# Latent attention and gated FFN: the value product of a block takes all parts of its four steps but the last

## What was changed

`value_pieces` lays the `nk` matmuls of each block over a list of parts ("spots"). The last spot of the list is dropped, so that a block's matmuls lie in 6, 7, 4 and 3 spots where they lay in 7, 8, 5 and 4, for b % 4 = 0, 1, 2, 3. The first spot of a block stays, and `put_out` follows the last matmul. Matmuls in each spot, worked out from the code:

| b % 4 | steps (n % 16) | before | after |
|---|---|---|---|
| 0 | 7 to 10 | 0 1 0 1 0 1 1 | 0 1 1 0 1 1 - |
| 1 | 11 to 14 | 1 1 1 1 1 1 1 1 | 1 1 1 1 1 1 2 - |
| 2 | 15 to 2 | 2 2 3 2 3 | 3 3 3 3 - |
| 3 | 3 to 6 | 4 4 4 4 | 5 5 6 - |

```diff
--- before.py
+++ after.py
@@ -429,7 +429,7 @@
     at = {}
     for b in range(NS // 4):
         nk = 4 * (b % 4) + 4
-        spots = [(n, p) for n in range(4 * b + 7, 4 * b + 11) for p in range(parts_of(n))]
+        spots = [(n, p) for n in range(4 * b + 7, 4 * b + 11) for p in range(parts_of(n))][:-1]
         for k, spot in enumerate(spots):
             at[spot] = (b, nk * k // len(spots), nk * (k + 1) // len(spots))
     return at
```

## The computation

```python
xn = layernorm(x)                                   # x: [8, 2048, 2048], one sequence a core
q_a = rmsnorm(xn @ w_q_a, q_a_ln_w)                 # 1536 wide
q_nope, q_pe = split((q_a @ w_q_b).reshape(b, s, 16, 128 + 64))
ckv, k_pe = split(xn @ w_kv_a)                      # 512 and 64 wide
ckv = rmsnorm(ckv, kv_a_ln_w); q_pe, k_pe = rope(q_pe), rope(k_pe)
scores = (q_nope . (ckv @ w_uk) + q_pe . k_pe) * 192 ** -0.5    # 16 heads
attn = softmax(where(causal, scores, -inf))
y = sum over heads of (attn @ (ckv @ w_uv)) @ w_o
h = silu(xn @ w_gate) * (xn @ w_up)                 # 8192 wide
out = x + y + h @ w_down
```

## Where the time went without the edit

| what | before |
|---|---|
| time, median of 3 runs | 4284.03 us (4283.37 to 4365.87) |
| profiled execution, its own time | 4284.59 us |
| its span (slowest core) | 4283.0 us |
| spans of the eight cores | 4256.5 to 4283.0 us |
| mean granted TensorE clock | 0.974 to 0.980 |
| TensorE matmul busy, whole span | 3967.4 us (93%) |
| first and last matmul of the value product start at | 497.3 and 1381.2 us |

### Profiler output for the unedited kernel

How to read it: one execution, slowest core, us unless ns; L and a number is a source line. 1 busy time by engine, 2 the same in 40 slices (tenths; PEclk the granted TensorE clock), 3 DMA queues, 4 the chain that set the end, 5 groups by cost and what they waited for, 6 DMA issues and landing times.

```text
span 4283.0 us, 50545 instructions; the slowest of 8 cores (4256.5 to 4283.0 us)
## 1 busy us (share of the span) xinstructions
PE 3967.4 (93%) x18792; PEld 1831.9 (43%) x18792; DVE 1042.8 (24%) x2303; ACT 820.0 (19%) x1581; POOL 335.0 (8%) x548
## 2 busy tenths in 40 slices
PE   3599788888885899999999999999999999999999
PEld 1244344444442344444444444444444444444444
DVE  3421477777775001010100000001010101000000
ACT  2223466665664000000000000000000000000000
POOL 1110100000000000000000000000000000000000
PEclk9799999999997999999999999999999999999999
DMA  7311455555544544444446556744444444566664
GB/s 173 108 40 20 92 105 102 110 106 100 104 99 102 108 79 74 74 79 79 75 73 137 101 94 116 150 84 75 74 79 79 75 74 78 111 118 118 114 99 88
DMA packets 397022, 403.48 MB, mean 94 GB/s; under 512 B 298608, under 2 KB 317168, under 8 KB 393968
## 3 DMA queue, kind: packets, MB, share of 16 engines
q0 software_dynamic: 69408, 240.74, 34.6%
q1 hardware_dynamic: 327376, 159.50, 14.9%
HBM read 536.03 MB, written 33.55 MB: 133 GB/s over the span
## 4 chain that ended last, share of the span: by engine, by line
PE 67%; DMA 0%; issue 0%; DVE 0%; DVEq 0%; POOLq 0%
PE pb L876 41%; PE pb L898 26%; DMA w<-wgu 0%; DVE xo L929 0%; DVEq L928 0%; DVEq L927 0%; POOLq L766 0%
## 5 line engine op out<-in xcount | busy, mean ns | idle before, releaser
L876 PE MATMUL pb<-act_sb,w 128*128 128x512 bf16 x8192 | 1770.7, 379 | 22.4 <-DMA w<-wgu 22.4
L876 PEld LDWEIGHTS pb<-act_sb,w 128*128 128x128 bf16 x8192 | 802.0, 98 | 990.6 <-issue 25.6
L898 PE MATMUL pb<-w,h_sb 128*128 128x512 bf16 x4096 | 885.0, 379 | 0.0
L898 PEld LDWEIGHTS pb<-w,h_sb 128*128 128x128 bf16 x4096 | 400.8, 98 | 483.3
L924 DVE TENSOR_TENSOR h_sb<-sil,pb 128x512 bf16<-128x512 f32 x256 | 176.1, 688 | 1627.8 <-PE pb L876 1627.8
L913 ACT ACTIVATE sil<-pb 128x512 f32<-128x512 f32 x256 | 152.8, 597 | 2160.3 <-PE pb L876 2160.3
L739 ACT ACTIVATE p<-sc,ebias,smr 128x1024 bf16<-128x1024 f32 (+7 forms) x384 | 367.2, 956 | 307.5 <-DVE ebias L698 238.3
L695 DVE TENSOR_REDUCE mx<-sc 128x1 f32<-128x1024 f32 (+7 forms) x384 | 348.7, 908 | 68.8 <-PE sc L626 55.9
L929 DVE TENSOR_TENSOR xo<-pb,xo 128x512 f32<-128x512 f32 x64 | 44.2, 691 | 1061.0 <-PE pb L898 1061.0
L823 POOL DMA_DIRECT2D w<-wgu x256 | 135.7, 531 | 1776.0 <-PE pb L876 1558.7
L640 PE MATMUL po<-pT,v 128*128 128x512 bf16 (+3 forms) x640 | 189.1, 379 | 76.2 <-ACT o_st L749 59.5
(11 more groups left out here) (97 smaller groups left out, 1684.0 us busy)
## 6 DMA issues: line engine op xcount, KB each, us to landing
w<-wgu POOLq DMA_DIRECT2D x256, 512.0 KB, 6.2
w<-wdn POOLq DMA_DIRECT2D x128, 512.0 KB, 7.2
x_t<-x SPq DMA_DIRECT2D x16, 1024.0 KB, 6.6
xo<-x SPq DMA_DIRECT2D x64, 256.0 KB, 5.6
w<-wo POOLq DMA_DIRECT2D x32, 512.0 KB, 6.2
out<-xo SPq DMA_DIRECT2D x64, 256.0 KB, 6.8
xnt_scr<-xnT SPq DMA_DIRECT2D x4, 2048.0 KB, 12.9
o_scr<-o_st SPq DMA_DIRECT2D x64, 128.0 KB, 2.1
```

What stands on the lines that cost most here:

```text
L876: mm = e.matmul(PS[2 * s + kind][:, :], w_sb[w % NW][:, ec * 128:(ec + 1) * 128], act_sb[:, ec * 1024 + half * 512:ec * 1024 + half * 512 ...
L898: mm = e.matmul(PS[tt][:, :], src[:, k * 1024 + tt * 128:k * 1024 + (tt + 1) * 128], w_sb[w % NW][:, q * 512:(q + 1) * 512], start=(c == 0 ...
```

## Measured

Faster: a run takes 0.59% less time than it did.

The changed kernel takes 4258.96 us (median), against 4284.03 us before: 25 us less. The ratio of the two is 0.9941, with a 95% interval of 0.9918 to 0.9963. The profiled execution took 4258.41 us, and the spans of its cores are 4237.7 to 4256.9 us (4256.5 to 4283.0 us before). The mean granted clock is 0.975 to 0.979 (0.974 to 0.980 before), so over the whole span it explains nothing of the difference.

The account below looks back on a forecast made before the run. Within attention TensorE was taken as fullest (175 us of every 200, VectorE 155). Two places a head gave 16 times 1.7 to 2.6 us, 27 to 42 us, centre 33 us: 4251 us, range 4228 to 4276 us.

Parts of the forecast that it names:

- the wait for the accumulator's copy: First value matmul of a block waits for ScalarE's copy, 59.5 us in 31 waits; nearly all was to go.
- From block 1 to block 2: Where block 1 gives way to 2, VectorE nearly always busy: 1.68 us wait goes, 0.6 to 1.2 us a head gained.
- From block 2 to block 3: Where block 2 gives way to 3, TensorE sets the pace: 1.79 us wait goes, 1.1 to 1.4 us a head gained.
- their 0.49 us: Block 2 to 3: three matmuls, 0.49 us, move ahead of the rope fill, so its bank wait (18.7 us in all) grows.
- The other side: Slower case in attention: delayed scores and fill, held-up exponentials, each 1 us a head more than won; about 4290 us.
- five and six value matmuls in steps 3 to 5 delaying scores and fill: Steps 3 to 5: the fuller spots delay scores and fill behind them, costing 1 us a head more than is won.
- the early copy holding up exponentials: On ScalarE: the accumulator's copy, now earlier, holds up exponentials, costing 1 us a head more than is won.

## Looking back

### Why the prediction was right, and where its sum was off

The prediction said faster by less than 2%, 4251 us in a range of 4228 to 4276 us. The kernel took 4259.0 us. The range was wider than the sum of its terms: they came to 27 to 42 us, and the measured 25 us lie just under them.

**The main cause is the wait for the accumulator's copy, and it was named.** A head has 16 steps (0 to 15), one for each tile of 128 query rows, and four blocks (0 to 3) of 512 rows. The value product of a block is laid over parts ("spots") of four steps, and the change leaves out the last spot. Before, the first value matmul of a block waited 60 us in all for ScalarE to empty the one accumulator; with the last spot dropped this is 4.9 us. With the kernel before left as it was and only this wait taken away (ScalarE copying a constant tile) the time fell from 4284 to 4237 us. With the spot dropped only in the two blocks whose end nobody waited for, attention was as long as before (878.3 against 878.8 us, mean of eight cores), and the time was 4278 us (ratio 0.9978 to 1.0002). So the waits are the cause, and ending a block earlier is worth little or nothing by itself. The changed kernel gets 25 of those 46 us.

**From block 1 to block 2 the prediction counted 0.6 to 1.2 us a head, and took that gain as kept; this is the step that failed.** The place itself gave more. Between the mask matmuls (one in each step) of step 14 and of step 2 in the next head the changed kernel saves 21.4 us in 15 heads, 1.4 us a head. That is more than was counted, which went by VectorE's idle time of 0.61 us. But most of it is a loan. With the spot dropped in the block that ends here, and in no other, these steps brought 21.5 us and the next four cost 18.6 us; attention as a whole got 6.0 us shorter (mean of eight cores), 0.4 us a head, and the time fell by 11 us, 0.7 us a head.

**From block 2 to block 3 it counted 1.1 to 1.4 us a head, and the loan falls due there.** In the changed kernel this place gave only 5.3 / 15 = 0.35 us a head. By itself it was sized about right: with the spot dropped in the block that ends here, and in no other, the time fell by 19.3 us, 1.2 us a head. The prediction had a part of what comes back: the next rope fill, which computes the rotary part of the next heads' queries, waits for its bank, and value matmuls were moved away from in front of it. It charged that with their 0.49 us. The rope wait grew by 13.0 us over 14 heads (18.8 to 31.8 us), 0.9 us each. Two things add up there. TensorE comes to the bank earlier, because it no longer waits at block 2, and VectorE, which empties the bank, is no earlier by as much: with the second block's spot dropped alone, the rope wait grew by 9.1 us with nothing moved next to it. And fewer matmuls stand between the two rope fills, three for five; with the third block's spot dropped alone the wait grew by 5.4 us. With six there in the changed kernel the rope wait fell to 26.4 us and these steps from 179.2 to 171.6 us.

**TensorE's clock was left out of the sum.** Before the change, on core 5, TensorE waited 1.27 us for the rope bank and soon after 1.79 us for the copy, and was busy 1.38 of 4 us; the granted clock fell to 0.50. First TensorE's lines, then the stretches (stretch, busy us of matmuls, weight loads, VectorE, ScalarE, GpSimd, granted clock, DMA share, GB/s):

```profile
918.91 0.38 PE L622 MATMUL sc<-kT,qT 128*128 128x512 bf16 x1
919.12 0.38 PE L623 MATMUL sc<-kpe,qpe 128*128 128x512 bf16 x1
...
920.83 1.02 PE L586 MATMUL pj<-qaT,wqp 128*128 128x512 bf16 x4 [1.27 <-DVE rt L668]
923.64 1.86 PE L640 MATMUL po<-pT,v 128*128 128x512 bf16 x4 [1.79 <-ACT o_st L749]
925.30 0.63 PE L622 MATMUL sc<-kT,qT 128*128 128x512 bf16 x1
925.73 0.63 PE L623 MATMUL sc<-kpe,qpe 128*128 128x512 bf16 x1
```

```profile
920.00:924.00 4.00, 1.38 (x5) 0.46 (x6) 3.52 (x9) 1.65 (x4) 3.17 (x5) 0.83 0.28 63
924.00:928.00 4.00, 4.00 (x13) 1.64 (x12) 1.09 (x3) 0.46 (x2) 0.20 (x1) 0.50 1.01 139
```

The changed kernel, core 5, at the same place in the head: one wait of 2.18 us for the rope bank, and the clock falls again, for a shorter time:

```profile
912.00:916.00 4.00, 2.60 (x16) 1.22 (x14) 3.45 (x12) 1.29 (x5) 0.00 (x0) 1.00 0.93 223
916.00:920.00 4.00, 3.22 (x10) 1.15 (x11) 3.47 (x9) 1.23 (x3) 3.22 (x5) 0.76 0.28 61
920.00:924.00 4.00, 4.00 (x19) 1.88 (x18) 2.20 (x6) 1.39 (x4) 0.14 (x1) 0.81 0.92 150
```

And the kernel before without the copy wait, core 6, where the rope wait of 1.39 us stands alone:

```profile
912.00:916.00 4.00, 2.90 (x16) 1.46 (x17) 3.53 (x10) 1.40 (x4) 2.90 (x5) 1.00 0.56 95
916.00:920.00 4.00, 4.00 (x22) 1.92 (x20) 3.58 (x8) 1.71 (x4) 0.48 (x1) 1.00 1.02 176
```

0.50 is the lower of the two levels, 1.2 GHz, and 1.00 the upper, 2.4 GHz. At 0.50 the matmuls of 512 columns start 0.43 us apart (925.30 and 925.73 above); at 1.00 they start 0.21 us apart (918.91 and 919.12). The Trainium skill ("TensorE: Matmul & The Clock Gate", Part 1: The HAM clock gate) says that the array's clock is gated to the lower level when the engine has been idle and released by activity. This trace agrees on the two speeds; here the clock fell although the idle time was short and broken by matmuls.

How much of this there is can be summed from the traces: steps 2 to 6 of the first 15 heads, mean of cores 0, 2, 5 and 7, in us.

| kernel | all waits of TensorE | time at 0.50 | length of these steps |
|---|---|---|---|
| before | 47.0 | 42.7 | 184.5 |
| before, without the copy wait | 27.7 | 9.4 | 151.4 |
| last spot dropped in the second block alone | 54.4 | 69.1 | 203.1 |
| last spot dropped in the third block alone | 33.0 | 18.8 | 156.4 |
| last spot dropped in the first and fourth block alone | 46.9 | 15.4 | 182.2 |
| changed | 39.6 | 38.4 | 179.2 |
| changed, six matmuls ahead of the rope fill | 36.0 | 29.9 | 171.6 |

An estimate from these rows: if time at 0.50 costs half of itself, the waits and the clock together make these steps 36 us shorter with the copy wait taken away (33.1 measured), and 21 us longer with the spot dropped in the second block alone (18.6 measured). So in these steps the low clock is worth about as much as the waits. Without the copy wait both go together. The change took 7.4 us of waits here and left the time at 0.50 nearly as it was, 38.4 for 42.7 us. Beside the kernel without the copy wait, the changed one has 11.9 us more of waits and 29.0 us more at 0.50 in these steps, and they are 27.8 us longer; by the same estimate the clock is the larger part of that. The estimate fits worst with the spot dropped in the first and fourth block alone: 14 us shorter by it, 2.3 us measured; four more value matmuls stand in these steps there in each head, which is a part of the difference.

**One cost was not seen.** Steps 10 to 14 take 6.3 us more, with as many value matmuls as before. Block 0 now ends in the first part of step 10, and its copy stands on ScalarE ahead of the copy of the new keys in the second part. TensorE's next fill waits for that copy (changed kernel, core 5, ScalarE and then TensorE):

```profile
941.35 0.59 ACT L749 CAST o_st<-po 128x512 bf16<-128x512 f32 x1
```

```profile
942.56 1.89 PE L580 MATMUL pj<-qaT,wqn 128*128 128x512 bf16 x8 [0.28 <-ACT kT L729]
```

This wait is new; the waits of this kind went from 15 to 30, and from 10.7 to 15.0 us. With the spot dropped in the first and fourth block alone, the same 30 waits and 5.3 us in these steps appear, so it comes from there, from which of the two was not taken apart; with it dropped in the second or third alone the steps take 254.6 and 253.6 us, and there are 15 such waits, as before.

**The other side did not come.** The prediction's way to a slower kernel was five and six value matmuls in steps 3 to 5 delaying scores and fill, and the early copy holding up exponentials. Its figure of about 4290 us does not follow from the 1 us a head that it names, which is 16 us over 16 heads and so about 4300 us. A cost near the second kind exists (6.3 us), of another copy and not of exponentials, and it is a quarter of the gain. The first is a part of the 17 us that the new places cost when no copy is awaited in either kernel; how much of that is the five and six, and how much the rope bank, was not taken apart.

### What to carry to other kernels

A wait that stands largest in the list is worth taking away, but its worth is read at the next place where the same engine meets a slower one: here 55 us of waits went, 30 us came back as other waits, and the change got 25 us of the 46 us that removing the wait alone gives. Work moved to end a block earlier should leave the cover of the next wait as it was, and only where a block's end is awaited: the blocks whose end nobody awaited brought no shorter attention and made steps 10 to 14 longer by 5 us. The step that suggests itself, the last spot dropped in the second and third block only, was not run. When an early result needs a copy on a shared engine, look at which copy then comes second.

### What the runs showed of the hardware that I had not expected

Waits of one to two microseconds can cost more than their length. One of 1.27 us and one of 1.79 us, with about a microsecond of matmuls between, were followed by more than four microseconds at a granted clock of 0.50. It does not happen every time: on core 5 of the kernel before, the clock fell in four of the nine heads with exactly these two waits. In the changed kernel, core 5, a single wait of 2.18 or 2.19 us was followed by 0.50 in all seven heads that had it. Single waits of 1.39 or 1.40 us (core 6, the kernel before without the copy wait) and of 1.70 us (core 4, the spot dropped in the third block alone) were mostly followed by 1.00: the clock fell in one of eight and one of seven heads.

The same two waits with other work around them cost less clock. With the spot dropped in the first and fourth block alone, the waits of steps 2 to 6 are as before (46.9 against 47.0 us), four more value matmuls stand in these steps, and the time at 0.50 is 15.4 us against 42.7 us. Why is open.

More clock did not make attention shorter there. The granted clock of attention rose from 0.97 to 0.99. First the kernel before, then that one, both core 5, 500 to 1300 us:

```profile
500.00:1300.00 800.00, 693.65 (x3663) 340.04 (x3663) 627.32 (x1589) 501.85 (x1045) 51.77 (x62) 0.97 0.53 104
```

```profile
500.00:1300.00 800.00, 684.47 (x3659) 336.06 (x3657) 628.48 (x1587) 497.81 (x1046) 51.79 (x62) 0.99 0.52 104
```

TensorE is busy 9 us less there, for about as many matmuls, and VectorE's busy time is the same. From the first to the last mask matmul attention takes 878.6 us on this core, against 880.5 us. What TensorE saved it then mostly spent waiting: the wait for the exponentials grew from 19.4 to 24.5 us and the one for the copy of the keys from 10.7 to 14.9 us. Which of them sets the pace was not tested.
